# Two-layer GNN on one core: a semaphore of their own for the source indices of an edge chunk

**Profiler page.** How to read it: one execution, slowest core, us unless ns; L and a number is a source line. 1 busy time by engine, 2 the same in 40 slices (tenths; PEclk the granted TensorE clock), 3 DMA queues, 4 the chain that set the end, 5 groups by cost and what they waited for, 6 DMA issues and landing times. The chain is left out here.

```text
span 4273.0 us, 81315 instructions
## 1 busy us (share of the span) xinstructions
PE 3471.4 (81%) x24167; PEld 3239.0 (76%) x24167; DVE 2212.4 (52%) x5557; ACT 1715.0 (40%) x2766; POOL 3067.2 (72%) x3202
## 2 busy tenths in 40 slices
PE   6887777777777777777678888888888888888888
PEld 3887777777777777777547888888888888888885
DVE  3777777676777767677473333333333333333333
ACT  3655556565555555555352222222222222222223
POOL 4777777777777777777347777777777777777772
PEclk9999999999999999999895555555555555555557
DMA  6333333333333333333232222222222222222221
GB/s 170 76 73 75 73 75 73 73 74 73 75 73 74 73 74 74 73 75 73 63 97 60 58 57 58 58 57 57 58 57 58 57 58 57 58 57 57 57 57 46
DMA packets 398438, 292.81 MB, mean 69 GB/s; under 512 B 266467, under 2 KB 341755, under 8 KB 398300
## 3 DMA queue, kind: packets, MB, share of 16 engines
q0 software_dynamic: 100032, 205.87, 21.3%
q1 hardware_dynamic: 289948, 81.55, 8.5%
q10 hardware_dynamic: 8386, 4.57, 0.4%
HBM read 271.33 MB, written 20.32 MB: 68 GB/s over the span
## 5 line engine op out<-in xcount | busy, mean ns | idle before, releaser
L605 POOL DMA_INDIRECT he<-h_table,src_i x1563 | 1528.1, 978 | 488.7 <-issue 475.3
L1313 POOL DMA_INDIRECT msg<-p_table,src x1563 | 1476.0, 944 | 485.4 <-issue 475.8
L1345 PE MATMUL p_edge<-r_win,hotT 80*128 80x128 f32 x3136 | 735.6, 429 | 262.9 <-DVE msg L1430 262.6
L1430 DVE TENSOR_TENSOR msg<-msg,p_edge 128x512 f32<-128x512 f32 x392 | 252.0, 684 | 1298.3 <-DMA msg<-p_table,src 1298.3
L1345 PEld LDWEIGHTS p_edge<-r_win,hotT 80*128 80x128 f32 x3136 | 683.5, 330 | 298.1 <-issue 297.5
L1357 PE MATMUL p_sum<-hot,msg 128*128 128x80 f32 x3136 | 714.9, 423 | 0.8 <-DVE acc L1442 0.8
L1357 PEld LDWEIGHTS p_sum<-hot,msg 128*128 128x128 f32 x3136 | 693.1, 333 | 0.9 <-issue 0.9
L1392 ACT ACTIVATE msg<-msg 128x1024 f32<-128x1024 f32 x196 | 207.1, 1056 | 1014.1 <-DVE msg L1430 844.2
L650 PE MATMUL p_score<-qk_win,heT 128*128 128x80 f32 x3136 | 447.3, 265 | 0.0
L650 PEld LDWEIGHTS p_score<-qk_win,heT 128*128 128x128 f32 x3136 | 433.5, 192 | 0.0
L1386 ACT ACTIVATE hotT<-p_hot 80x512 f32<-80x512 bf16 x392 | 211.1, 588 | 532.3 <-PE p_hot L1333 532.3
(11 more groups left out here) (177 smaller groups left out, 4513.5 us busy)
## 6 DMA issues: line engine op xcount, KB each, us to landing
feat<-in_edge_attr_dram SPq DMA_DIRECT2D x196, 128.0 KB
he<-h_table,src_i POOLq DMA_INDIRECT x1563
msg<-p_table,src POOLq DMA_INDIRECT x1563
qk_win<-qk_table SPq DMA_DIRECT2D x196, 40.0 KB
qk_two<-qk_table SPq DMA_DIRECT2D x392, 20.0 KB
r_win<-r_table SPq DMA_DIRECT2D x196, 40.0 KB
qk_table<-qk SPq DMA_DIRECT2D x13, 512.0 KB, 3.5
h_table<-h_rows ACTq DMA_DIRECT2D x13, 258.0 KB, 3.9
```

The source lines that it names most:

```text
L605: e.indirect_dma_start(out=he[u][:, j, 0:ROW], out_offset=None, in_=h_table[:, :], in_offset=bass.IndirectOffsetOnAxis(ap=src_i[u][:, j:j ...
L1313: e.indirect_dma_start(out=msg[u][:, j, :], out_offset=None, in_=p_table[:, :], in_offset=bass.IndirectOffsetOnAxis(ap=src_i[u][:, j:j + 1 ...
L1345: mm = e.matmul(p_edge[h][:, j % 4, :], hotT[:, j * P:(j + 1) * P], r_win[u][:, :], start=True, stop=True)
L1430: e.tensor_tensor(part, part, p_edge[h][:, :, :], ALU.add).then_inc(both_done[h], 1)
```

**Old kernel.**

- time, median of 3: 4275.99 us (4275.75 to 4276.66)
- profiled execution, its own time: 4274.87 us
- its span: 4273.0 us
- PE busy: 3471.4 us (81%)
- POOL (GpSimd) busy: 3067.2 us (72%)
- DVE busy: 2212.4 us (52%)
- ACT busy: 1715.0 us (40%)
- mean granted clock of TensorE: 0.756 of full speed
- layer 0's gathers: first at 62.6 us, last at 2072.3 us
- layer 1's first gather: 2242.89 us

**Reference program.**

```python
def _transformer_conv(h, src, dst, edge_attr, Wq, bq, Wk, bk, Wv, bv, We):   # layer 0
    q, k, v = h @ Wq.T + bq, h @ Wk.T + bk, h @ Wv.T + bv
    e = edge_attr @ We.T                       # edge_attr = [msg, cos(|last_update[src] - t| * time_w + time_b)]
    kj = k[src] + e
    alpha = jnp.sum(q[dst] * kj, axis=-1) / jnp.sqrt(MEM)
    amax = jax.ops.segment_max(alpha, dst, num_segments=N)
    alpha = jnp.exp(alpha - amax[dst])
    asum = jax.ops.segment_sum(alpha, dst, num_segments=N)
    alpha = alpha / (asum[dst] + 1e-16)
    return jax.ops.segment_sum((v[src] + e) * alpha[:, None], dst, num_segments=N)
...
h = x @ Wx.T + bx                              # layer 0
h = h + tanh(h @ A.T + _transformer_conv(h, ...) + b_ac)
x = _layernorm(x + tanh(h))
...
e_in = jnp.concatenate([x[src], x[dst]], axis=-1)                            # layer 1
agg = jax.ops.segment_sum(_mlp(e_in, We1, be1, We2, be2), dst, num_segments=x.shape[0])
x = _layernorm(x + (x + _mlp(jnp.concatenate([x, agg], axis=-1), Wn1, bn1, Wn2, bn2)))
```

**Modification.** The load of the source indices gets a semaphore of its own in each slot and layer. GpSimd waits for that one before a chunk's gathers, in place of all four transfers (layer 0) or three (layer 1). The others stay on `loaded`, for which VectorE waits where it uses the destinations, and now also ahead of `phases` in layer 0, where it uses `when`. No transfer is added, removed or reordered.

```diff
--- before.py
+++ after.py
@@ -472,6 +472,7 @@
             p_top, p_qbk = p_small[:, P:P + W], p_small[:, P + W:P + 2 * W]
 
             loaded = [sem(f"loaded{k}") for k in range(SLOTS)]
+            src_in = [sem(f"src_in{k}") for k in range(SLOTS)]
             win_in = [early_sem(f"win_in{k}") for k in range(SLOTS)]
             rows_in = [sem(f"rows_in{k}") for k in range(SLOTS)]
             q_full = early_sem("q_full")
@@ -571,7 +572,7 @@
                             again(e, sum_full, val(e, count(c) - SLOTS + 1))
                             e.sem_inc(passed, 1)
                             with nc.allow_non_contiguous_dma(reason="order of the last chunk's edges"):
-                                e.dma_start(src_i[u][:, :], src[bass.ds(at, CH)].rearrange(by_p, j=J)).then_inc(loaded[u], 16)
+                                e.dma_start(src_i[u][:, :], src[bass.ds(at, CH)].rearrange(by_p, j=J)).then_inc(src_in[u], 16)
                                 e.dma_start(when[u][:, :], edge_weight[bass.ds(at, CH)].rearrange(by_p, j=J)).then_inc(loaded[u], 16)
                                 e.dma_start(feat[u][:, :, :], edge_attr[bass.ds(at, CH), :].rearrange("(j p) f -> p j f" if is_last(c) else "(p j) f -> p j f", j=J)).then_inc(loaded[u], 16)
                                 e.dma_start(dst_c[u][:, :], dst[bass.ds(at, CH)].rearrange(by_p, j=J)).then_inc(loaded[u], 16)
@@ -598,7 +599,7 @@
                     def _(e):
                         def gather(c):
                             u = c[1]
-                            e.wait_ge(loaded[u], val(e, (c[0] + base) * 64 + 64))
+                            e.wait_ge(src_in[u], val(e, (c[0] + base) * 16 + 16))
                             e.sem_inc(passed, 1)
 
                             for j in range(SKIP if is_last(c) else 0, J):
@@ -776,6 +777,7 @@
 
                             i, u = c
                             n1 = val(e, count(c) + 1)
+                            e.wait_ge(loaded[u], val(e, (c[0] + base) * 48 + 48))
                             e.wait_ge(rows_in[u], val(e, gathered(c, r)))
                             e.tensor_tensor(gap[:, :], he[u][:, :, 0:1].rearrange("p j o -> p (j o)"), when[u][:, :], ALU.subtract).then_inc(gap_done, 1)
                             e.wait_ge(gap_done, n1)
@@ -798,7 +800,7 @@
                             i, u = c
                             n = count(c)
                             n0, n1 = val(e, n), val(e, n + 1)
-                            e.wait_ge(loaded[u], val(e, (i + base) * 64 + 64))
+                            e.wait_ge(loaded[u], val(e, (i + base) * 48 + 48))
                             if is_last(c):
 
                                 e.memset(dst_c[u][:, 0:DUP // P], -1).then_inc(cut_done, 1)
@@ -1257,6 +1259,7 @@
             p_iota = ctx.enter_context(nc.psum_tensor("p_iota", [P, W], F32))
 
             loaded = [sem(f"loaded1_{k}") for k in range(SLOTS)]
+            src_in = [sem(f"src1_in{k}") for k in range(SLOTS)]
             rows_in = [sem(f"rows1_in{k}") for k in range(SLOTS)]
             in_win_done = sem("in_win_done")
             hot_done = sem("hot_done")
@@ -1306,7 +1309,7 @@
                     def _(e):
                         def gather(c):
                             u = c[1]
-                            e.wait_ge(loaded[u], val(e, (c[0] + base) * 48 + 48))
+                            e.wait_ge(src_in[u], val(e, (c[0] + base) * 16 + 16))
                             e.sem_inc(passed, 1)
 
                             for j in range(SKIP if is_last(c) else 0, J):
@@ -1406,7 +1409,7 @@
                             i, u = c
                             n = count(c)
                             n0, n1 = val(e, n), val(e, n + 1)
-                            e.wait_ge(loaded[u], val(e, (i + base) * 48 + 48))
+                            e.wait_ge(loaded[u], val(e, (i + base) * 32 + 32))
                             again(e, hot_done, n0)
                             if is_last(c):
 
```

**Predicted.** GpSimd's stream of gathers was taken to set the pace in both edge loops. Shorter waits of 1.6 + 1.1 = 2.7 us off 4276.0 gave 4273.3 us, expected between 4268 and 4277.

**Outcome.** The kernel needs nearly the same time, 0.18% more.

| | before | after |
|---|---|---|
| time, median | 4276.51 us (4270.39 to 4283.22, 40 runs) | 4284.3 us (4278.04 to 4289.81, 40 runs) |
| ratio | | 1.0018, 95% interval 1.0013 to 1.0023 |
| profiled execution: time, span | 4274.87, 4273.0 us | 4283.82, 4282.0 us |
| mean granted clock of TensorE | 0.756 | 0.749 |

The account below looks back on a forecast made before the run.

Parts of the forecast that it names:

- In both edge loops GpSimd's stream of gathers sets the pace: Both layers' edge loops: 1563 gathers each, mean 978 and 944 ns, with 0.30 us issue each, make 3.98 of 4.27 ms.
- The shorter waits: GpSimd's waits: gathers start 1.6 us sooner at layer 0's second use of slot one, 1.1 us at layer 1's first chunk.
- the gain was swallowed: Layer 0's first chunk: starting some 1.4 us sooner gains nothing, as GpSimd stands still 7.17 us at slot one's second use.
- VectorE's added wait costs nothing: Steady state: VectorE's wait for the other three transfers ends before the gathered rows it awaits anyway; put at nothing.
- From there on no wait of GpSimd can take it back: Layer 0 after the first slot's second use: no later GpSimd wait undoes the 1.6 us gained.
- The way to the other side: Layer 0 phase shift: 53 us of longer gathers a fifth worse, adding 11 us, giving 4284 us; slower had chance 0.03.

**Why the prediction was wrong.**

**The measured outcome and its main cause.** The kernel became 7.8 us slower (4276.5 to 4284.3 us, ratio 1.0018), where 2.7 us less were forecast. The cause is the wait added to VectorE ahead of `gap`, its first operation on a chunk in layer 0. In five of the seven slots it displaced the wait for the gathered rows from `gap` to an instruction of its own, so that `gap` and all behind it came 55 to 86 ns later, 52 ns on the mean of all slots. GpSimd can't run ahead of that. Once in each chunk its fifth gather starts while VectorE is in `prob`, a subtraction with two inputs in SBUF, and ends only 0.82 us after it; the eighth gather releases the next `gap`, and `gap` leads to the next `prob`. A delay ahead of `gap` lengthens each round of this loop, from 10.245 to 10.303 us by the traces. In 196 chunks that is 11 us; from the first to the last gather layer 0 took 9.5 us longer. The wait alone, put into the kernel before, cost as much as the whole change (ratio 1.0019), and the change with the two waits in the other order cost nothing (0.9998).

**"In both edge loops GpSimd's stream of gathers sets the pace": right in layer 1, not the whole in layer 0.** In layer 0 a chunk took 10.245 us before, and eight gathers that nothing holds take 10.0. The rest is the time for which VectorE holds GpSimd, and the pace is that of the loop through both engines. With the second inputs of all three holding operations moved to PSUM, the gathers went from 985 to 945 ns, a chunk to 9.989 us and the time to 4229.5 us, 1.1% under the kernel before.

**The shorter waits: right, and small.** It forecast 1.6 us at the second use of the first slot and 1.1 us at layer 1's start. From the issue of the indices to the gather it became 2.40 instead of 4.18 us and 2.46 instead of 3.64 us, 1.8 and 1.2 us. At layer 0's first chunk GpSimd started 1.2 us sooner, for which 1.4 were forecast, and again it stood still at the second use of the first slot, for 5.1 us. That the gain was swallowed there is not shown: the indices were issued 0.96 us sooner than before (134.52 against 135.48 us), but in the other traces this issue lies anywhere from 133.1 to 136.4 us. The change with the two waits in the other order has these shorter waits without the loss, and its ratio (0.9989 to 1.0007) agrees with the forecast of 2.7 us less and with none.

**VectorE's added wait costs nothing: the step that failed.** The prediction argued that this wait "ends before the gathered rows come, for which it waits anyway". The wait does end long before. But in the trace after, `gap` carries one of the two waits, in five slots the early one, and the late one is a semaphore instruction of 21 ns between the rows and `gap`. The term was put at nothing, and it was 52 ns in each chunk, 10 us in 196. No row of the kernel before could show the size, but that an instruction might come behind the event that releases the chain should have been priced and not set to zero.

**"From there on no wait of GpSimd can take it back": true, and beside the point.** The time was taken back inside the gathers, which count as busy. Layer 0's gathers were busy for 1539.7 us instead of 1528.1; against that stand 3.9 and 1.3 us of shorter waits. By the profiled pair, layer 0's last gather started 8.4 us later, layer 1's last one 6.3 us later (4200.1 against 4193.8 us), and 2.7 us more of the difference of the spans lie behind it, in a tail that no experiment looked at.

**The way to the other side: the right place, and a size hit by luck.** The prediction named a shift of phase in layer 0, whose gathers cost 34 ns more than layer 1's, with 11 us and 4284 us, and gave slower a chance of 0.03. The gathers grew by 11.6 us and the time was 4284.3 us. But the 11 us were a fifth of the excess, a share taken without a reason, and what moved the two engines against each other was not "the new order of events" but the late `gap`. A mean of 978 ns beside a median of 945 in the same loop was a sign of a hold that was already there and would answer to anything that moved the two engines against each other; it should have been looked at gather by gather before the chance was set.

**How the hold works, as far as the runs show it.** A gather that finds a two-input operation of VectorE running about 125 ns after its start ends 0.82 us after that operation. That was so for `prob`, for `turns` (the phase of the time code) and for `other` (a mask), which in the kernel before cost 40.0, 3.7 and 7.6 us of longer gathers. A maximum with one input that was running at the starts of 192 gathers held none of them (944 ns), and neither did the operations above with their second inputs in PSUM (944 ns). The Trainium skill says the same in "SBUF — State Buffer", section "Who interferes with whom": a VectorE instruction with two SBUF inputs contends with a GpSimd instruction that reads SBUF, since its second input comes through the read interface that the two share. The trace agrees for these gathers, whose indices lie in SBUF; the interface itself no run shows. With `prob`'s second input alone moved, the fifth gather lost its 0.2 us and the eighth, which now met `other`, gained it (976 to 1145 ns), at a ratio of 1.0001: the loop through `other` is as long as the one through `prob`. Without any of the three holds the order of the two waits no longer mattered (0.9886 and 0.9888).

**The granted clock is not the cause.** In the profiled executions it was 0.756 before and 0.749 after. But the kernel before with the added wait alone was slower at the higher clock (medians 0.751 against 0.738), and the change with the waits in the other order was as fast as before at 0.734 against 0.738.

**What to carry to other kernels.**

When a mean is well above the median in a group of equal instructions on the engine that sets the pace, line the long ones up with what the other engines do at their starts before anything is moved, and free all of the operations that hold it: here one alone only handed the hold on to the next. A hold can close a loop through both engines, and then the engine that looks the busiest does not set the pace alone; add up the parts of a round and compare them with its time. In this kernel an added wait that was always fulfilled was free only where the wait that ends last stayed on the instruction that it releases. Writing that one first did it in six slots of seven, so look in the trace, slot by slot. Splitting the semaphore paid only at a stage's start, once per stage, while what it added at each chunk was paid each time.

**What the hardware showed that was not expected.**

- Indirect transfers of GpSimd were held by VectorE's plain `tensor_tensor`: 945 ns alone, and about 1.17 us in the steady state with an 0.82 us operation running at their start (1.66 us at the longest), 51 us in all over 1563 of them before.
- A wait that became an instruction of its own took 21 ns in the trace and moved the operation behind it by 55 to 86 ns, and by 102 ns where the late wait rode on a register instruction (1730 against 1628 ns). Where it was the early wait that rode on one, the cost could not be seen (1623 and 1635 against 1628 and 1636 ns).
- Three small inputs in PSUM (80, 80 and 32 numbers in a partition) left VectorE's operations as long as they were (0.82, 0.81 and 0.42 us) and took 1.1% off the kernel.
